# Sums over the probabilities of two chunks at a time, in the even slots, in the cross attention of a decoder layer

### What does this kernel compute?

```python
scores = jnp.einsum('bhqd,bhkd->bhqk', q, k) * SCALE
scores = scores + _temporal_bias(L_q, L_kv)[None, None, :, :]
attn = jax.nn.softmax(scores, axis=-1)
attended = jnp.einsum('bhqk,bhkd->bhqd', attn, v)
```

### Which lines change?

`values` of the chunks c-2 and c-1 are called one after the other in the even slots c; the odd slots have none. The last two chunks of a sequence are taken in slot 0 of the next period, and those of the last sequence after the loop. The places of all other calls stay.

```diff
                     if c == 0 and live(i, p - 1):
-                        values(i, p - 1, NC - 1)
-                    if c > 0 and live(i, p):
-                        values(i, p, c - 1)
+                        for last in (NC - 2, NC - 1):
+                            values(i, p - 1, last)
+                    if c > 0 and c % 2 == 0 and live(i, p):
+                        for done in (c - 2, c - 1):
+                            values(i, p, done)
...
             periods(pe, period)
-            values(0, B - 1, NC - 1)
+            for last in (NC - 2, NC - 1):
+                values(0, B - 1, last)
```

### What does the profiler show before the change?

The page is one execution under the profiler, slowest core; times in us unless marked ns, Lnnn a source line. Parts: engine busy times, 40 slices in busy tenths (PEclk is TensorE's granted clock), DMA queues, the critical chain, the costliest instruction groups (busy, mean ns, idle before and its releaser), DMA issues. The chain is left out here.

```text
span 1280.4 us, 33097 instructions
## 1 busy us (share of the span) xinstructions
PE 1005.7 (79%) x10840; PEld 712.9 (56%) x10840; DVE 973.9 (76%) x2479; ACT 696.6 (54%) x1138; POOL 790.3 (62%) x942
## 2 busy tenths in 40 slices
PE   3467327999999999999999999999999997830570
PEld 3215214666666666666666666666666665830450
DVE  4887848899898989988998889989898981470014
ACT  2334123666667766676766667766667755220332
POOL 2253038687788887788787778887788870107241
PEclk8789667999999999999999989999999999855695
DMA  6100044666666667665667766666766553901103
GB/s 195 48 1 1 35 112 107 146 164 170 172 166 147 154 160 168 174 169 146 154 164 172 174 150 152 154 156 167 178 169 149 131 142 97 336 0 33 40 28 95
DMA packets 97354, 168.94 MB, mean 132 GB/s; under 512 B 49994, under 2 KB 69242, under 8 KB 96792
## 3 DMA queue, kind: packets, MB, share of 16 engines
q1 hardware_dynamic: 95640, 165.98, 51.7%
q0 software_dynamic: 1664, 2.31, 0.6%
HBM read 80.89 MB, written 13.95 MB: 74 GB/s over the span
## 5 line engine op out<-in xcount | busy, mean ns | idle before, releaser
L894 DVE TENSOR_REDUCE b_mx<-psum 128x1 f32<-128x500 f32 x672 | 434.4, 668 | 52.4 <-PE psum L801 51.3
L848 ACT ACTIVATE b_prob<-psum 125x896 f32<-125x896 f32 x384 | 352.3, 917 | 90.6 <-PE psum L749 81.2
L801 PE MATMUL psum<-b_khi,b_qmax 128*128 128x500 f32 x672 | 312.3, 471 | 11.0 <-DVE b_mx L894 6.9
L749 PE MATMUL psum<-b_qstack,b_stack 123*125 123x224 f32 x1536 | 247.2, 284 | 47.7 <-DMA b_qstack<-bias_nodes 28.6
L749 PEld LDWEIGHTS psum<-b_qstack,b_stack 123*125 123x125 f32 x1536 | 217.7, 191 | 79.6 <-DMA b_qstack<-bias_nodes 35.9
L734 PE MATMUL psum<-b_prob,cross_vx 125*32 125x112 f32 x6144 | 229.1, 267 | 0.7 <-ACT b_prob L848 0.5
L734 PEld LDWEIGHTS psum<-b_prob,cross_vx 125*32 125x32 f32 x6144 | 135.6, 110 | 131.6 <-issue 125.5
L801 PEld LDWEIGHTS psum<-b_khi,b_qmax 128*128 128x128 f32 x672 | 129.4, 193 | 74.9 <-issue 40.8
L859 ACT ACTIVATE xin<-xin,ctx_shift,ctx_rstd 125x128 f32<-125x128 f32 x372 | 161.6, 486 | 6.0 <-POOL ctx_shift L186 6.0
L962 POOL TENSOR_TENSOR b_qstack<-b_qs,ct 96x896 fp32r<-96x896 f32 x96 | 158.5, 1677 | 0.0
L985 POOL TENSOR_TENSOR b_klo<-b_k,b_khi 128x500 fp32r<-128x500 f32 x96 | 129.3, 1347 | 14.1 <-POOL b_k L982 0.5
(11 more groups left out here) (207 smaller groups left out, 1148.5 us busy)
## 6 DMA issues: line engine op xcount, KB each, us to landing
b_stack<-b_khi SPq DMA_DIRECT2D x256, 187.5 KB, 3.3
b_qstack<-bias_nodes SPq DMA_DIRECT2D x384, 91.0 KB
b_stack<-b_klo SPq DMA_DIRECT2D x128, 187.5 KB, 3.6
xin<-ctx_in SPq DMA_DIRECT2D x32, 672.0 KB
c_w<-w SPq DMA_DIRECT2D x2, 2048.0 KB, 11.8
o_sums<-b_o SPq DMA_DIRECT2D x32, 112.0 KB, 2.4
c_o<-o_sums SPq DMA_DIRECT2D x4, 896.0 KB, 7.6
b_qs<-xq_split SPq DMA_DIRECT2D x96, 28.0 KB, 1.7
```

Of the source, the lines that this page charges most:

```text
L749: mm = pe.matmul(psum[0:CH, 2 * (c % 2) + g // 2, GC * (g % 2):GC * (g % 2 + 1)], stack[0:97 + 2 * HAT, n % 2, g, c * CH:(c + 1) * CH], qs ...
L801: pe.matmul(psum[:, BK[j % 2], 0:KB], qmax[:, n % 2, :, :].rearrange("p h q -> p (h q)")[:, m * 128:(m + 1) * 128], khi[:, n % 2, r * KB:( ...
L848: act.activation(prob[:, c % 3, :].rearrange("p (a c) -> p a c", a=2), psum[0:CH, 2 * (c % 2):2 * (c % 2) + 2, 0:HALF], ACT.Exp).then_inc( ...
L894: dve.tensor_reduce(mx[:, j % NMX, j // NMX:j // NMX + 1], psum[:, BK[j % 2], 0:KB], AX.X, ALU.max).then_inc(g_red, 1)
```

### What were the times without the change?

| | before |
|---|---|
| time, median of 3 runs | 1285.74 us (1283.4 to 1286.65) |
| the profiled execution: its own time | 1282.31 us |
| the profiled execution: its span | 1280.4 us |
| TensorE matmul busy | 1005.7 us (79%) |
| TensorE weight load busy | 712.9 us (56%) |
| VectorE busy | 973.9 us (76%) |
| GpSimd busy | 790.3 us (62%) |
| ScalarE busy | 696.6 us (54%) |
| L801 `maxima` matmuls, 672 | 312.3 us |
| L749 `scores` matmuls, 1536 | 247.2 us |
| L734 `values` matmuls, 6144 | 229.1 us |
| L894 VectorE reductions of the maxima, 672 | 434.4 us |

### Faster or slower?

The edit cost 0.75% of the run time.

| | before | after |
|---|---|---|
| time, median of 7 runs each | 1280.61 us (1279.61 to 1286.65) | 1290.98 us (1287.76 to 1298.08) |
| ratio of after to before | | 1.0075, 95% interval 1.0044 to 1.0106 |
| the profiled execution: its own time / its span | 1282.31 / 1280.4 us | 1289.08 / 1287.3 us |

The change makes the kernel about 10 us slower. The seven runs of before include the three that stood ahead of the prediction.

A forecast was written before the change was run, and what follows sets the result against it. The prediction took TensorE and VectorE as both close to full, TensorE a little more, each waiting for the other. Counting only the pairs in slots 8 and 0, 1285.7 - 11 = about 1275 us, range 1260 to 1292 us.

The forecast's parts named there:

- That TensorE saves time by the pairs: Behind each paired `values` group on TensorE: a wait of 0.17 us saved, six per period, 1.02 us per period.
- That the pairs in slots 2, 4 and 6 are neutral: In slots 2, 4 and 6 VectorE hardly idles, so TensorE's saving turns into a wait for VectorE; nothing counted.
- strongest way to slower: Even slots: pairs outlast VectorE's reductions in hand, 0.2 us idle in three slots per period, 19 us, 1305 us; slower: 0.20.
- That the pairs in slots 8 and 0 bring 11 us: In slots 8 and 0 alone the saving was counted: 2 x 0.17 x 32 = 11 us.
- the pair in slot 10: In slot 10 the pair stands behind the wait for the bias DMA, so its saving was not counted.
- TensorE as the fuller engine: In one period of 27.20 us TensorE is busy for 25.78 us, VectorE for 24.91 us; both close to full.

### Why was the prediction wrong?

The prediction was about 1275 us, 11 us under the 1285.7 us of the first three runs; the kernel became 0.75% slower (1290.98 against 1280.61 us).

**That TensorE saves time by the pairs: right, a little too large.** The prediction took 0.17 us for a pair, the wait of the load behind a lone group; two groups in a row take 0.90 us and one alone 0.52 us, which is 0.14 us, or 0.8 us a period of six pairs. The `values` matmuls were busy for 189.6 us in place of 229.1 us.

**That the pairs in slots 2, 4 and 6 are neutral: wrong, and this is the step that failed.** The prediction held that what TensorE saves there turns into a wait for VectorE, so no gain and no loss. But the saving isn't the only effect: the pair also moves the second maxima matmul of the slot back. VectorE was without a gap there (no idle time between reduction 5 and reduction 16), with at most the two blocks in hand that two PSUM banks hold. With the pairs it ran dry, for 0.35, 0.30 and 0.22 us before the reductions numbered 6, 12 and 16 (counted from 0), and time that a full engine loses isn't made up: in the odd slots TensorE had its maxima early and waited for VectorE to free a bank (72.7 us of waiting loads in 27 periods, 15.3 us before). Slots 1 to 6 went from 12.98 to 13.70 us. This is the main cause of the loss, and two kinds of run show it: with the pairs in slots 2, 4 and 6 alone the kernel took 1293.57 against 1283.03 us, and slots 1 to 6 took 13.65 us, about as long as with all six; and with VectorE reducing only half of each maxima block, so that it was far from full, slots 1 to 6 became shorter with the change, 12.40 against 12.63 us.

The prediction had this mechanism as its strongest way to slower, at 0.2 us in three slots and 1305 us. The idle times were larger, 0.87 us a period in all; against that, an idle time of 0.27 us that VectorE had in slot 1, which now has no sums, was gone. The total was smaller than the prediction's 19 us because the late slots took less: from slot 7 to the next slot 0 a period fell from 14.47 to 14.03 us. 0.72 - 0.44 = 0.28 us by these means, and 27.73 - 27.40 = 0.33 us between the starts of slot 0, are 8 to 10 us over 30 periods, about the measured difference.

**That the pairs in slots 8 and 0 bring 11 us: wrong too.** In the late slots TensorE idles at two places, 1.40 us a period before the change: at slot 10 until a DMA has brought the bias table, and at slot 0 until the row of negated maxima has come by DMA or ScalarE's exponential is done. The prediction counted the first for the pair in slot 10 alone, though the pair in slot 8 stands ahead of it, and passed over the second. With the pairs in slots 8, 10 and 0 alone this idle time grew to 1.85 us, by about what three pairs save, the late slots were no shorter (14.50 against 14.47 us), the pair in slot 0 starved VectorE as the early ones do (0.56 us of idle time behind it, 0.21 us before), and the kernel took 1289.41 against 1283.03 us, 0.41% slower. Saved time isn't the only reason for the longer waits: the change also moves the sums of chunk 8 behind the wait of slot 10 and those of chunk 10 behind that of slot 0, so that 0.50 us less work stands between slot 7's scores and the wait of slot 10 (7.05 against 7.55 us).

In the full change the late slots did take 0.44 us less, but mostly by way of the loss: with the pairs in slots 2, 4 and 6 alone, and the late work as before, they already took 0.31 us less. The traces show a path for it. In all eight kernels the scores of slot 10, where they waited, started on average 5.8 to 6.0 us after the bias table's DMA was sent; in SyncE's order that DMA stands behind those of keys and context of slots 6 and 7. It was sent 2.45 to 2.62 us after the start of slot 7's scores where slots 1 to 6 took 12.40 to 12.98 us, 2.29 to 2.30 us after it where they took 13.14 to 13.46 us, and 1.98 to 2.05 us after it where they took 13.65 to 13.70 us: the longer the early slots, the earlier the table is sent. The exchange goes the other way where the early slots got shorter: with VectorE's statistics moved into its gaps, slots 1 to 6 fell by 0.24 us against the change, and the idle time at slots 10 and 0 rose from 1.33 to 2.00 us (1298.56 us); with half reductions it rose from 1.63 to 2.33 us, and the change showed no gain (1273.06 against 1270.92 us).

So the early slots go at VectorE's pace, the late ones end on waits, for the bias table above all, and TensorE's 0.8 us a period could be had in neither. The prediction began with TensorE as the fuller engine, by 25.78 against 24.91 us of a period. The page of the Trainium skill titled Perfetto Trace Analysis says, under Identifying the Most-Contended Engine, that the busy share of matmuls is a poor measure of how near TensorE is to its limit, that the busy share of weight loads serves better, and that for VectorE occupancy is a fair one. For 27 periods of before that is 498.49 / 739.88 = 67% of weight loads against 665.14 / 739.88 = 90% for VectorE, and the early slots, where VectorE had no gap, agree with that reading.

What stays open: how much of the longer waits is saved time and how much the moved sums, why a bias table takes nearly 6 us from its sending, and whether the pairs would pay if it were sent earlier, or in the odd slots, where the sums of chunks 8 and 10 would stay ahead of the waits; none of it was tried. Nor is it settled why moving the statistics cost more in the late slots than it gave in the early ones.

### What carries over to other kernels?

Putting two pieces of work in a row saves a switch on their own engine, but it also nearly doubles the gap in what that engine hands to the next one (0.90 us for 0.52 us here). Compare that gap with the work which the next engine has in hand (here two PSUM banks), and if that engine has no idle time in the stretch, count every shortfall as lost. Where a later stretch of the loop ends on a transfer, time saved ahead of it is waited away there, and work moved behind the wait no longer fills it. So take the sum by stretch with the wait that ends each, not by busy time over the whole loop.

### What did the runs show of the hardware?

The same VectorE operation with two operands from SBUF has different durations in one period. In these lines of VectorE's timeline of the kernel after, the last step of the keys' rotation (L942, three times a period) takes 0.74 us and then 1.09 us, and 1.63 us for the third:

```profile
655.17 0.74 DVE L942 SCALAR_TENSOR_TENSOR b_kt<-b_kt,off,tab 128x500 f32<-128x500 f32 x1
...
657.88 1.09 DVE L942 SCALAR_TENSOR_TENSOR b_kt<-b_kt,off,tab 128x500 f32<-128x500 f32 x1
...
660.38 1.63 DVE L942 SCALAR_TENSOR_TENSOR b_kt<-b_kt,off,tab 128x500 f32<-128x500 f32 x1
```

The means of the three over 27 periods are 0.74, 1.49 and 1.51 us before and 0.74, 1.23 and 1.68 us after. The first runs before GpSimd starts on the same keys, beside small operations of GpSimd (125x12), and always takes 0.74 us; the others begin while GpSimd works on the keys, here on these two operations:

```profile
657.18 1.25 POOL L985 TENSOR_TENSOR b_k<-b_kt 128x500 f32<-128x500 f32 x1
...
660.23 1.24 POOL L984 TENSOR_TENSOR b_khi<-b_kt 128x500 fp32r<-128x500 f32 x1
```

The operations of GpSimd end at 658.43 and 661.47 us, VectorE's at 658.97 and 662.01 us, 0.54 us later each time. It is 0.53 to 0.54 us in each of the 63 steps of the trace of before, and of the 63 of that of after, that began while GpSimd was at work on the keys: the VectorE step ends a fixed time after the GpSimd operation that it met, as if it had waited for it. A run without GpSimd's work wasn't tried. VectorE's busy time thus depends on when it meets GpSimd: it is 3.3 us less after than before, in 27 periods of the same operations, and so its idle time rose by 12.1 us where the stretch rose by 8.7 us.
